# Graph layers of a two-layer GNN and expert kernel: adjacency block as loaded weight, 512 streaming columns, next layer's weights applied first

## What was changed

- The roles in `sum_of` are swapped: a 128x128 block of the widened adjacency is the loaded weight and the 512 columns of `hp[:, j, :]` (both halves side by side) stream. Sums come out by rows, one PSUM bank for a tile. A pass has 4 tiles (the last two passes of a layer 3 and 2), so there are 3 layers of 13 passes; DMA blocks, widening and column sums have 512 columns (384, 256).
- `hp` holds h times `W_agg` of the coming layer, and h times `W_self` plus bias ("own") is a third part in DRAM. So the aggregate needs only scaling and adding own: `scaled` makes two operations on DVE. Then two transposes (`turn`), relu on the way back (ACT), and two products with 512 columns of the next layer's weights (`times`); the third layer has none of these. POOL stores each tile (`keep`) and fetches its own part (`fetch_own`).
- The degree comes out as one column for a tile, so its reciprocal is 4 columns wide, and stays in SBUF.
- `att_weights` also multiplies `W_in` by both matrices of layer 0 (`wc`, `bc`); `layer_rows` takes the place of `gnn_rows` and `gnn_split`, multiplies by `wc` (512 columns) and writes `hp` in SBUF directly. `gnn_rows` stays for irregular inputs, behind a branch.
- `g.X` stays in SBUF, so its store (L1519) and reload (L2582) go.

```diff
 def att_weights(g):
...
+            pool.dma_start(w1[:, :, :], g.inp["L1_gnn_W_in"].rearrange("(k p) c -> p k c", p=P)).then_inc(loaded1, 16)
...
+            pool.wait_ge(made1, 4)
+            pool.dma_start(g.wc.rearrange("(k p) c -> p k c", p=P), wc[:, :, :]).then_inc(kept1, 16)
+            pool.dma_start(g.bc, bc[:, :]).then_inc(kept1, 16)
+            pool.wait_ge(kept1, 32)
...
+            pe.wait_ge(loaded1, 80)
+            for c in range(KD):
+                for k in range(KD):
+                    ins = nc.tensor.transpose(ps[:, 3 + c, k * P:(k + 1) * P], w1[:, k, c * P:(c + 1) * P], g.ident[:, :])
...
+            for k in range(KD):
+                for c in range(KD):
+                    nc.tensor.matmul(ps[:, 3 + k, :], wt1[:, c, k * P:(k + 1) * P], both(c), start=c == 0, stop=c == KD - 1)
+            for c in range(KD):
+                ins = nc.tensor.matmul(ps[0:1, 5, :], b1[:, c:c + 1], both(c), start=c == 0, stop=c == KD - 1)
...
+def layer_rows(g):
...
+            def split(i):
+                for u in range(G):
+                    dve.wait_ge(product, G * i + u + 1)
+                    if i:
+                        dve.wait_ge(stored[u], 16 * i)
+                    dve.tensor_tensor(both[:, u, :], ps[:, u, :], bias[:, :], ALU.add).then_inc(summed, 1)
+                dve.wait_ge(summed, G * (i + 1))
+                high = g.hp[:, G * i:G * (i + 1), 0:D]
+                link(dve.tensor_copy(high, both[:, :, 0:D]))
+                link(dve.tensor_tensor(g.hp[:, G * i:G * (i + 1), D:2 * D], both[:, :, 0:D], high.bitcast(F32), ALU.subtract))
...
 def gnn_layers(g):
...
+    WIDTHS = [4] * 11 + [3, 2]
...
+    AR, WR, HR = 10, 4, 4
+    TURN = [5, 15, 25, 35]
+    PRODUCT = [j + 4 for j in TURN]
     DEGREE = NT - 3
...
+            def fetch_own(r, t):
+                if r >= HR:
+                    pool.wait_ge(evac, r - HR + 1)
+                if r >= NT:
+                    kept_upto(r - NT + 1)
+                pool.dma_start(own_rows[:, r % HR, :], kept[:, t, 2 * D:3 * D]).then_inc(own_in[r % HR], 16)
...
+            def refill(layer, q):
+
+                kept_upto((layer - 1) * NT + G * q + G)
+                pool.wait_ge(a_done, NT * (layer * NW - 1) + G * q + G)
+                pool.dma_start(hp[:, G * q:G * (q + 1), :].bitcast(F32), refills[:, q, :, 0:2 * D]).then_inc(hp_in[q], 16)
...
             def sum_of(n, j):
-                for d in range(KD):
-                    for a in range(2):
-                        for h in range(2):
-                            ins = nc.tensor.matmul(ps[:, bank(n, 2 * d + h), 0:HB],
-                                                   hp[:, j, a * D + d * P:a * D + (d + 1) * P],
-                                                   wide[:, (NT * n + j) % WR, h * HB:(h + 1) * HB],
-                                                   start=j == 0 and a == 0, stop=j == NT - 1 and a == 1)
+                for r, t, u in tiles(n):
+                    ins = nc.tensor.matmul(ps[:, bank(n, u), :], wide[:, (NT * n + j) % WR, u * P:(u + 1) * P], hp[:, j, :],
+                                           start=j == 0, stop=j == NT - 1)
                 ins.then_inc(a_done, 1)
...
+            def turn(n, r, u):
+                pe.wait_ge(evac, r + 1)
+                for k in range(KD):
+                    ins = nc.tensor.transpose(ps[:, bank(n, u), k * P:(k + 1) * P], hn[:, r % HR, k * P:(k + 1) * P], g.ident[:, :])
...
+            def times(n, r, u):
+                pe.wait_ge(w_in[n // NW], 48)
+                pe.wait_ge(ht_ready, r + 1)
+                for k in range(KD):
+                    ins = nc.tensor.matmul(ps[:, bank(n, u), :], ht[:, r % 2, k, :], w[:, k].rearrange("p a c -> p (a c)"),
+                                           start=k == 0, stop=k == KD - 1)
...
+            def scaled(n, r, t, u):
...
+                dve.scalar_tensor_tensor(h, ps[:, bank(n, u), 0:D], inv[:, t:t + 1], own_rows[:, r % HR, :],
+                                         ALU.mult, ALU.add).then_inc(half, 1)
+                dve.wait_ge(half, r + 1)
+                dve.scalar_tensor_tensor(h, ps[:, bank(n, u), D:2 * D], inv[:, t:t + 1], h,
+                                         ALU.mult, ALU.add).then_inc(evac, 1)
+
+            def next_own(n, r, u):
+                dve.wait_ge(high, r + 1)
...
+                dve.tensor_tensor(parts[:, r % 2, 2, :].bitcast(F32), ps[:, bank(n, u), D:2 * D], b[:, :], ALU.add).then_inc(own, 1)
+                dve.tensor_tensor(parts[:, r % 2, 1, :], ps[:, bank(n, u), 0:D], parts[:, r % 2, 0, :].bitcast(F32),
+                                  ALU.subtract).then_inc(low, 1)
...
+                    for r, t, u in before:
+                        if j == TURN[u] - 3:
+                            scaled(n - 1, r, t, u)
+                        if r < (L - 1) * NT and j == PRODUCT[u] + 4:
+                            next_own(n - 1, r, u)
...
             with ExitStack() as s2:
-                g.H = alloc(s2, "H0", [P, NT, D])
-                gnn_rows(g)
-                gnn_split(g)
-        gnn_layers(g)
-        with ExitStack() as sx:
-            g.X = alloc(sx, "X1", [P, NT, D])
+                g.hp = alloc(s2, "hp", [P, NT, 2 * D], F32R)
+                layer_rows(g)
+                gnn_layers(g)
...
             sp.dma_start(g.H[:, :, :], tiles_of(g.hout)).then_inc(loaded, 16)
-            sp.dma_start(g.X[:, :, :], tiles_of(g.kept)).then_inc(loaded, 16)
-            sp.wait_ge(loaded, 32)
+            sp.wait_ge(loaded, 16)
```

More of the change, by code:

```diff
@@ L1518, in _ @@
         def _(sp):
[L1519 to L1525, removed]
+            sp.dma_start(w[:, :, :], g.wc.rearrange("(k p) c -> p k c", p=P)).then_inc(loaded, 16)
@@ new lines, in _ @@
+        @block.tensor
+        def _(pe):
+            pe.wait_ge(loaded, 32)
+            for i in range(NG):
+                for u in range(G):
+                    pe.wait_ge(rows_ready, G * i + u + 1)
+                    if i:
+                        pe.wait_ge(summed, G * (i - 1) + u + 1)
+                    for k in range(KD):
+                        ins = nc.tensor.transpose(ps[:, u, k * P:(k + 1) * P], rows[:, u, k * P:(k + 1) * P], g.ident[:, :])
+                    ins.then_inc(turned, 1)
+                for u in range(G):
+                    pe.wait_ge(xt_ready, G * i + u + 1)
+                    for k in range(KD):
+                        ins = nc.tensor.matmul(ps[:, u, :], xt[:, u, k, :], w[:, k, :], start=k == 0, stop=k == KD - 1)
+                    ins.then_inc(product, 1)
@@ L1735, in widen @@
                 engine.wait_ge(a_done, t - WR + 1)
[L1736 removed]
+            copy(wide[:, t % WR, 0:cols], adj[:, t % AR, 0:cols]).then_inc(done, 1)
         @block.scalar
         def _(act):
[L1740 to L1747 removed]
@@ L1764, in _, with turned_back, high_part @@
-            split(PASSES - 1)
+            def turned_back(n, r, u):
+                act.wait_ge(turned, r + 1)
+                if r >= 2:
+                    act.wait_ge(product, r - 1)
+                act.activation(ht[:, r % 2].rearrange("p k c -> p (k c)"), ps[:, bank(n, u), 0:D], ACT.Relu).then_inc(ht_ready, 1)
+            def high_part(n, r, u):
+                act.wait_ge(product, r + 1)
+                if r >= 2:
+                    act.wait_ge(stored[r % 2], 16 * (r // 2))
+                act.copy(parts[:, r % 2, 0, :], ps[:, bank(n, u), 0:D]).then_inc(high, 1)
@@ new lines, in last @@
+            def last(r):
+                act.wait_ge(evac, r + 1)
+                act.activation(hn[:, r % HR, :], hn[:, r % HR, :], ACT.Relu).then_inc(final, 1)
+            for n in range(PASSES + 1):
+                before = tiles(n - 1) if n else []
+                for j in range(NT):
+                    if n < PASSES and not on_dve(NT * n + j):
+                        widen(act, n, j, act.copy, by_act)
+                    for r, t, u in before:
+                        if r >= (L - 1) * NT:
+                            if j == TURN[u] + 3:
+                                last(r)
+                            continue
+                        if j == TURN[u] + 3:
+                            turned_back(n - 1, r, u)
+                        if j == PRODUCT[u] + 3:
+                            high_part(n - 1, r, u)
```

421 lines of the change are left out of this document (214 added, 207 removed).

## The computation

```python
deg = maximum(segment_sum(ones, dst), 1)
h = layernorm(x) @ W_in + b_in
for l in range(3):
    agg = segment_sum(h[src], dst) / deg
    h = relu(agg @ W_agg[l] + h @ W_self[l] + b_hid[l])
x = x + (h @ W_out + b_out)
```

## Baseline

| What | Value |
|---|---|
| Time, median of 3 runs | 6491.98 us (6491.85 to 6494.88) |
| Profiled execution, time | 6488.31 us |
| Profiled execution, span | 6486.7 us, mean granted TensorE clock 0.839 |
| PE busy over the span | 5387.4 us (83%), 23143 matmuls |
| DVE, ACT, POOL busy | 2772.2, 2217.6, 1858.9 us |
| `sum_of` (L1668) busy | 1782.6 us in 8232 matmuls |
| DMA over the span | 506.25 MB, mean 78 GB/s |

### One profiled run, no edit

The page is one execution under the profiler, slowest core; times in us unless marked ns, Lnnn a source line. Parts: engine busy times, 40 slices in busy tenths (PEclk is TensorE's granted clock), DMA queues, the critical chain, the costliest instruction groups (busy, mean ns, idle before and its releaser), DMA issues. The chain is left out here.

```text
span 6486.7 us, 78269 instructions
## 1 busy us (share of the span) xinstructions
PE 5387.4 (83%) x23143; PEld 4110.1 (63%) x23143; DVE 2772.2 (43%) x7281; ACT 2217.6 (34%) x5334; POOL 1858.9 (29%) x1911
## 2 busy tenths in 40 slices
PE   5577777777258999999995999999999999438992
PEld 4344444444145667767665888899999999435651
DVE  3677777777847411111144666522222221330013
ACT  1466666666112122222223444322222222111112
POOL 0666566664000577777700000000000000020004
PEclk8555555556559999999997999999999999759996
DMA  2444444432122000000016222432243222212112
GB/s 87 134 118 122 115 121 119 116 102 59 58 61 77 6 6 6 6 0 6 6 41 245 80 67 79 136 105 84 75 159 93 76 72 69 89 40 91 52 58 86
DMA packets 425631, 506.25 MB, mean 78 GB/s; under 512 B 89800, under 2 KB 360681, under 8 KB 425283
## 3 DMA queue, kind: packets, MB, share of 16 engines
q1 hardware_dynamic: 322028, 274.41, 14.4%
q0 software_dynamic: 96160, 220.37, 11.4%
q10 hardware_dynamic: 7096, 7.35, 0.3%
HBM read 361.77 MB, written 140.98 MB: 78 GB/s over the span
## 5 line engine op out<-in xcount | busy, mean ns | idle before, releaser
L1668 PE MATMUL gl_ps<-gl_wide,gl_hp 128*128 128x448 f32 x8232 | 1782.6, 373 | 96.1 <-DMA gl_hp<-parts 69.1
L1668 PEld LDWEIGHTS gl_ps<-gl_wide,gl_hp 128*128 128x128 f32 x8232 | 1546.2, 189 | 238.2 <-issue 72.0
L953 PE MATMUL gs_ps<-gs_rows,gs_ohf 128*128 128x260 f32 x1760 | 995.2, 668 | 301.8 <-ACT gs_rows L890 201.8
L1736 ACT CAST gl_wide<-gl_adj 128x896 fp32r<-128x896 uint8 x686 | 645.3, 941 | 1071.9 <-PE gl_ps L1668 1056.7
L840 POOL DMA_INDIRECT gs_rows<-gtable,gs_idx x880 | 855.8, 972 | 529.2 <-issue 371.4
L1317 POOL DMA_INDIRECT adj<-m_value,m_place x832 | 806.0, 969 | 518.3 <-issue 263.1
L953 PEld LDWEIGHTS gs_ps<-gs_rows,gs_ohf 128*128 128x128 f32 x1760 | 425.6, 299 | 473.5 <-ACT gs_rows L890 345.8
L1333 PE MATMUL m_ps<-m_xg,m_w 128*128 128x448 f32 x1792 | 687.4, 543 | 40.4 <-DMA m_w<-in_L_ffn_W 29.3
L890 ACT ACTIVATE gs_rows<-gs_rows 128x64 f32<-128x64 f32 x2640 | 698.4, 338 | 0.0
L1351 PE MATMUL m_ps<-m_w,m_hid 128*128 128x256 f32 x3136 | 687.6, 380 | 12.2 <-DVE X L1408 12.2
L1351 PEld LDWEIGHTS m_ps<-m_w,m_hid 128*128 128x128 f32 x3136 | 596.4, 190 | 111.1 <-issue 20.2
(11 more groups left out here) (339 smaller groups left out, 4975.2 us busy)
## 6 DMA issues: line engine op xcount, KB each, us to landing
gl_adj<-adj SPq DMA_DIRECT2D x1029, 112.0 KB, 2.2
adj<-gs_zero SPq DMA_DIRECT2D x49, 784.0 KB
gl_hp<-parts POOLq DMA_DIRECT2D x21, 1792.0 KB, 19.3
parts<-gl_parts POOLq DMA_DIRECT2D x14, 1792.0 KB, 7.6
n_w<-in_L_ffn_w SPq DMA_DIRECT2D x16, 1024.0 KB, 11.6
gs_rows<-gtable,gs_idx POOLq DMA_INDIRECT x880
adj<-m_value,m_place POOLq DMA_INDIRECT x832
parts<-sp_parts SPq DMA_DIRECT2D x7, 1792.0 KB, 6.5
```

The lines of the kernel that those rows point to most:

```text
L953: nc.tensor.matmul(ps[:, sl % U, 0:D + HEADS], ohf[:, (sl // U) % 2, sl % U, :], slot_row(z, sl)[:, 0:D + HEADS], start=True, stop=True).t ...
L1668: ins = nc.tensor.matmul(ps[:, bank(n, 2 * d + h), 0:HB], hp[:, j, a * D + d * P:a * D + (d + 1) * P], wide[:, (NT * n + j) % WR, h * HB:( ...
L1736: copy(wide[:, t % WR, :], adj[:, t % AR, :]).then_inc(done, 1)
```

## Expected

TensorE's rate was taken to bound the layer stage. Layers -151, end of layers -12, fetch -17, before the layers -17 and att_weights +18 sum to -179 us, giving a median of 6313 us, range 6190 to 6395.

## Measured

The edit saved 3.3% of the run time.

| What | Before | After |
|---|---|---|
| Time, median of 4 runs | 6491.91 us | 6279.72 us (6277.88 to 6281.50) |
| Ratio, 95% interval | | 0.9674 (0.9657 to 0.9691) |
| Profiled execution, time | 6488.31 us | 6280.72 us |
| Its span | 6486.7 us | 6279.1 us |

The change takes 212 us off, where 179 had been forecast. Five stretches account for it, read as in the earlier trace rows. The windows of the kernel after, with length, PE, PEld, DVE, ACT, POOL, granted clock, DMA share and GB/s: the row stage up to the first aggregate product, layers 0, 1 and 2, the end of the layers, and `fetch`.

A forecast was written before the change was run, and what follows sets the result against it.

The forecast's parts named there:

- The aggregate products: Layer stage: 7203 products of 512 columns at 0.2316 us with a fixed excess, 1668 us; bounds 1554 and 1688.
- Update: Layers 0 and 1: 98 tiles at 1.98 us for two transposes and two products each, 194 us.
- The narrow passes: Layer 0's passes of two and three tiles: DVE longer by 3 us with two, about level with three; 5 us.
- The boundaries: Two layer boundaries: waiting for the reloads of hp, 6 us each, 12 us in all, between 0 and 20 each.
- Stage: First to last aggregate product: 1892 us against 2043.3 before, a saving of 151 us.
- the late pass ends: Rival: a gap and slower products at each of 39 pass ends, 5.2 us each, 203 us, total 6516 us; chance 0.05.
- After the layers: End of the layers 38.4 against 50.3 us, -12 us; fetch moves half the bytes, -17 us.
- att_weights: Weight preparation: 12 added pieces of 512 columns, with transposes, copies and stores, +18 us (12 to 25).
- Before the layers: Row stage, split and first loads: 126 us with seven groups at 15 us, against 142.9; -17 us (-5 to -25).
- the growing excess: Rival for the aggregate products: excess grows with columns, 0.234 us each, 6333 us; chance 0.60 together with the forecast.
- the vanishing one: Rival for the aggregate products: nothing beyond the columns, 0.216 us each, 114 us less, 6199 us; chance 0.17.
- DVE as the bound of layer 0: Rival: DVE's pass takes 60 us instead of 48, 12 passes lose 6 us each, 6385 us; chance 0.18, shared with boundaries.

The follow-up runs named there:

- e12: Changed kernel with 64 instead of 128 adjacency columns loaded as weight in 47 of 49 aggregate products of a pass and tile: 6286.8 us.
- e3: Changed kernel with 320 instead of 512 columns of hp streaming in the aggregate products, all but the first step of a pass: 5848.47 us.
- e7: Changed kernel with the second of the two products left out of each tile's update in the layers: 6201.97 us.
- e5: Changed kernel without the reloads of hp between layers and without TensorE's wait for them: 6253.21 us, ratio 0.9634.
- e2: Changed kernel with 448 instead of 512 columns of hp streaming in the aggregate products, all but the first step of a pass: 6115.23 us.
- e4: Changed kernel with a reciprocal of 896 columns on scratch data put ahead of the short one in layer 0: 6353.76 us.

## Afterwards

### Why the prediction was right, and where it was off

- **The aggregate products** (1668 us): right in kind, mis-sized. TensorE's rate bounds the stage, columns stay, and the gain is in what a product costs beyond them. The excess was carried over from 448 columns as 18 ns; it is 13.3 at 512, so 7203 x 0.2267 = 1633 us, 35 us less. So fewer products alone, at the old excess, were worth 20 us (1688 to 1668), and the other 35 came from a smaller excess at 512 columns, between the forecast's value and its lower bound. A fixed excess was the right form between 320 and 512 columns; the row that it was taken from, 448, is the odd one. The guess about its cause, the weight load, fails as far as the load's length goes: half a load doesn't lower it (e12), and products of 320 columns run closer together than a load lasts (e3). The Trainium skill, "TensorE: Matmul & The Clock Gate", Part 2, gives 215.7 ns as the measured distance of back-to-back products of 512 columns, in its own words with no budget for weight loads; no run here shows it.
- **Update** (194 us): 98 x 2.03 = 199 us, on the path (e7). **`degree`** (13 us): 0.96 a pass, 12.5. **The narrow passes** of layer 0 (5 us): nothing with three tiles, 42.15 us against the 41.45 of layer 1, which are 147 x 0.2267 + 4 x 2.03, and `degree`; 1.2 with two, where `degree` waits for DVE's column sums without any reload too (e5):

```profile
4116.18 0.61 PE L1815 MATMUL gl_ps<-ones,gl_cs 128*128 128x1 f32 x4 [1.24 <-DVE gl_cs L1894]
```

- **DVE in layer 0**: 489.16 of 662.13 us busy, so not the bound of a pass of four tiles, as forecast; the column sum costs 691 ns, the value worked out from two widths.
- **The boundaries** (12 us): 24.7. The forecast priced TensorE's wait for `hp`, and that is 1.7 us; the idle time ahead of the products, 16.9 us, lies within the forecast's 20, but behind ACT's widening and not behind the reloads. The step that failed is another: the reloads were set against TensorE alone and not against the blocks that share the DMA engines with them, although the paragraph before it gave the blocks' ring as 9 us.
- **Stage**: 1633 + 199 + 12.5 + 1.2 + 24.7 = 1870 us and 2.5 us of the very first pass, which with 47.92 us is that much over 44.43 + 0.96 (granted clock 0.74 in its first 10 us); measured 1872.7, forecast 1892. The two larger errors, the products (-35) and the boundaries (+13), partly cancelled, and that is luck. The largest share of the stage's 171 us isn't the products: with the forecast's prices for the kernel before (8232 x 0.205, 140 updates at 1.73, 147 turns at 0.45 us) the products give 55 us and the update 109, an estimate; some 47 come from the start and the late pass ends of layer 0, and `degree`, the boundaries and the first pass take 41 back. Of the update's 109 us some 42 return in `layer_rows`, whose products of a group take 12.2 us instead of 6.2.
- **After the layers** (-12 and -17): -11.7 and -16.0. **`att_weights`** (+18): +16.1.
- **Before the layers** (-17): -29.2. A group was costed at 15 us; it takes 13.6, on DVE and TensorE alike. The timeline of one group, DVE first (norm from L1588, adds L1608, copy L1611, difference L1612), then TensorE:

```profile
3375.97 2.38 DVE L1588 BATCH_NORM_STATS2 gj_st<-X 128x6 f32<-128x256 f32 x7
...
3382.01 4.27 DVE L1608 TENSOR_TENSOR gj_both<-gj_ps,gj_bias 128x512 f32<-128x512 f32 x7
3386.31 1.23 DVE L1611 CAST hp<-gj_both 128x1792 fp32r<-128x1792 f32 x1
3387.57 2.02 DVE L1612 TENSOR_TENSOR hp<-gj_both,hp 128x1792 fp32r<-128x1792 f32 x1
...
3385.28 1.69 PE L1639 MATMUL gj_ps<-ident,gj_rows 128*128 128x128 f32 x14
...
3386.81 12.18 PE L1644 MATMUL gj_ps<-gj_w,gj_xt 128*128 128x512 f32 x28
...
3398.83 1.69 PE L1639 MATMUL gj_ps<-ident,gj_rows 128*128 128x128 f32 x14
```

  The seven adds take 4.27 us (4.8 were costed), the copy 1.23 (between 1 and 2), and links between them nearly nothing; the turn takes 1.53 from start to start. The 2.4 of the earlier trace rows was no price of the transposes: that turn, at a granted clock of 1.00, waits for each of the seven bias adds on DVE:

```profile
3395.44 2.40 DVE L1480 TENSOR_TENSOR H<-gi_ps,gi_bias 128x256 f32 x7
```

  3398.83 - 3385.28 = 13.55 us for a group; the first takes 15.7, so the seven are 97.5 us instead of 105. Another 4.3 us are saved ahead of the first group (8.6 instead of 10.5) and behind the last (7.6 instead of 10).
- **The rivals**: the growing excess and the vanishing one both fall to e2 and e3; the late pass ends cost 6.5 us each where they exist (e4), and they don't here. DVE as the bound of layer 0 appears only when the products are cut to 320 columns (e3).

### What to carry to other kernels

When a stage is bound by TensorE, count products and read the excess over columns from a long steady row at each shape, because it may differ (13.3 ns at 320 and 512 columns here, 16.8 to 20 at 448). Fewer, wider products save that excess and no more; here the products that were left out of the update saved at least as much. A transfer that TensorE needs is not the only price of a burst: look up what else is in flight then, and compare its landing time under load with the lead that its ring gives at the shortest step. Lead on both sides, an earlier issue and 14 more slots, cost no time here and gave the whole of the loss back.

### What the runs showed of the hardware

The excess of a float32r product over its columns lay between 13 and 20 ns: 13.3 ns at 512 columns with either operand loaded and at 320, 16.8 to 20 at 448, and 16.7 at 512 with a load of 64 columns. It neither grows with the columns nor shrinks with the load, and its cause is open.

Blocks of 64 KB on SP's queue landed in 2.0 us at the median without reloads, in 9.9 (at most 16.7) while POOL's queue had six reloads of 1792 KB given at once, and in 4.4 (at most 7.5) with the reloads spread. The Trainium skill, "DMA: Bandwidth & Descriptors", section on queues, rings and completion order, says that a DMA engine takes turns between the queues that have work, a packet at a time. The landing times show that taking turns doesn't keep a small transfer quick; no run here looks at single packets.
